# A first stage whose normalising, mixing and differences are moved ahead within the step

## The chip, the cores and the metric

The kernel runs on one core of a Trainium2 chip. The metric is the time of one execution on the device in microseconds (us), as the median of several runs. The core has five engines that run their own instruction streams and meet through semaphores: PE (TensorE, matrix products), DVE (VectorE), ACT (ScalarE), POOL (GpSimd) and SP (SyncE, which here issues the DMAs).

## The reference, cut to what matters

The input x has 4 sequences of 2048 tokens with 256 channels. The first half, to which the change belongs, is:

```
xn = layernorm(x)
q, k, v = split(xn @ w_qkv.T)              # 16 heads of 16
q, k = rope(q), rope(k)
x_prev = xn shifted by one token (zero first)
xr = mu_r * xn + (1 - mu_r) * x_prev
xk = mu_k * xn + (1 - mu_k) * x_prev
r = sigmoid(xr @ W_r.T);  k_act = relu(xk @ W_k.T) ** 2
x = x + softmax(q k.T / 4) v @ w_out.T + b_out + r * (k_act @ W_v.T)
```

The second half normalises x again and adds a recurrent attention block and a merged feed-forward block with tanh. Everything is float32.

## The kernel before, in words

The kernel has three stages, divided by a barrier of all engines (`end_phase`). The first computes q, k, v, the rotary embedding and the feed-forward part of the first half; q and k go to HBM, v stays in SBUF, x plus bias plus feed-forward goes to HBM. The second does the softmax attention of all heads. The third does the rest. The change touches the first stage only.

The first stage works on chunks of 512 tokens: 4 sequences ("turns") of 4 chunks c, 16 steps in all. The first 3 turns are a loop in which the 4 steps are written out, the last turn is written out behind it. The order of the work is written by hand: each engine has a function `step` with a fixed order, and between engines there are semaphores.

Step c in the order of each engine:

- PE: the projections qk (4 banks) and v (2), then `fk` (2) and `r` (2) from the mixed input, then the transposes of the next chunk's normalised input (`xn_transposes`, 2 banks), then `fv` (2) from k_act. It waits for `xnt_ready` (transposes evacuated), `mix_ready` (input mixed), `xn_ready` (next chunk normalised) and `kact_ready`.
- ACT: `split_hi(0)`, `split_hi(1)` (the high part of the rotated q and k), `keep_v` (2 pairs), `relu` (2), the square, `split_hi(2)`, `split_hi(3)`, `gate` (2, a tanh), then `evacuate_t` for the next chunk: it copies the transposes from PSUM to `xn_t`, copies the last token of the chunk before in front, drains and signals `xnt_ready`.
- DVE: waits until POOL has done all four `low` of the step before, then `rotate(0)` to `rotate(3)` (each a product with cos and a shuffle of PSUM), then `norm` of the next chunk, then, when the gates and the bias are there, `r_gate` (2) and `x_in` (2, the sum), then `mix` of the next chunk (4), which waits for `dif_ready`.
- POOL: adds the bias to x_in, `rotate(0)`, `rotate(1)`, `low(0)`, `rotate(2)`, `low(1)`, `rotate(3)`, `low(2)`, `low(3)`, and then `difference` of the next chunk (`x_dif` = chunk minus the same shifted by a token), which waits for `xnt_ready`. Each `rotate` is a product with sin, a drain and a sum.
- SP: loads chunk c + 3, stores four tiles of q and k as they come ready, and stores x_in.

The seven PSUM banks that carry results are handed out in the fixed order of the list `step1`, round and round. Each item is a wait of PE for the bank to be free (`claim`), and of its reader for the bank to be full (`arrived`). 14 items make a step, so each item's bank is used by the item 7 places on. Input x_in has four buffers, xn, xn_t and x_mix two each; x_dif, k_act, r_cos and r_sin are not doubled over steps.

Of the kernel before, what the change touches and what calls it, by code (L numbers as in the profile page):

```python
# [38 lines left out]
def build(nc, a, out):  # L39
# [12 lines left out]
    with top:  # L52
# [183 lines left out]
        TURNS = B - 1  # L236

        def step1(c, more):
            return ([("qk", c, j) for j in range(4)] + [("v", c, 0), ("v", c, 1), ("fk", c, 0), ("fk", c, 1),
                    ("r", c, 0), ("r", c, 1)] + [("t", c + 1, 0), ("t", c + 1, 1)] * more  # L240
                    + [("fv", c, 0), ("fv", c, 1)])

        SEG1 = {"head": [], "loop": [0, 1, 2, 3], "tail": [0, 1, 2, 3]}
        ring1 = Ring(0, [("t", 0, 0), ("t", 0, 1)], sum((step1(c, True) for c in SEG1["loop"]), []),
# [52 lines left out]
        def there(segment, c):  # L297

            return segment != "tail" or c < NC
# [235 lines left out]
        def _(pe):  # L535
# [17 lines left out]
            def by_token(banks, item, pair, stationary, weights, n_k, offset=0):  # L553

                dst = banks.claim(item)
                for i in range(2):
                    t0 = offset + (2 * pair + i) * P
                    for kt in range(n_k):
                        last = mm(dst[:, i * D:(i + 1) * D], stationary[:, kt, t0:t0 + P],
                                  weights[:, kt, :], start=(kt == 0), stop=(kt == n_k - 1))  # L560
                last.then_inc(banks.full(item), 1)
# [27 lines left out]
            def xn_transposes(banks, turn, c):  # L589
                pe.wait_ge(xn_ready, turn * NC + (c + 1))  # L590
                for ct in range(DT):
                    transposes(banks, ("t", c, ct), xn[c % 2],
                               lambda src, t: src[:, t, ct * P:(ct + 1) * P])
# [4 lines left out]
            def step(segment, turn, c):  # L598
                banks, p = Banks(pe, ring1, segment, turn), c % 2
                pe.wait_ge(xnt_ready, turn * NC + (c + 1 + OPEN))  # L600
                for j in range(4):
                    by_channel(banks, ("qk", c, j), w_qk, slice(j * P, (j + 1) * P), xn_t[p], DT, 1)
                for pair in range(2):
                    by_token(banks, ("v", c, pair), pair, xn_t[p], w_v, DT, 1)
                pe.wait_ge(mix_ready, turn * NC + (c + 1))
                for j in range(DT):
                    by_channel(banks, ("fk", c, j), wf_k, slice(j * P, (j + 1) * P), x_mix[p][:, 1], DT)
                for pair in range(2):
                    by_token(banks, ("r", c, pair), pair, x_mix[p][:, 0], wf_r, DT)
                if there(segment, c + 1):  # L610
                    xn_transposes(banks, turn, c + 1)
                pe.wait_ge(kact_ready, turn * NC + (c + 1))
                for pair in range(2):
                    by_token(banks, ("fv", c, pair), pair, k_act, wf_v, DT)
# [99 lines left out]
            banks = Banks(pe, ring3, "head", 0)  # L714
# [64 lines left out]
        def _(act):  # L779
            def copy(dst, src):  # L780
                return nc.scalar.activation(dst, src, ACT.Copy)  # L781
# [19 lines left out]
            def step(segment, turn, c):  # L801
                banks = Banks(act, ring1, segment, turn)

                def split_hi(j):
                    act.wait_ge(rot_ready, turn * (4 * NC) + (4 * c + j + 1))
                    act.wait_ge(parts_stored[j], turn * (16 * NC) + (16 * c + OPEN_DMA))
                    copy(parts[j][:, 0, :].bitcast(F32R), r_cos[j][:, :]).then_inc(hi_ready, 1)

                def keep_v(pair):
                    item = ("v", c, pair)  # L810
                    src = banks.arrived(item).rearrange("p (t h d) -> p t h d", t=2, h=H)
                    for i in range(2):
                        last = copy(v_all[:, bass.ds(turn * H, H), c * TT + 2 * pair + i, :], src[:, i])
                    last.then_inc(banks.free(item), 1)

                def relu(j):

                    item = ("fk", c, j)
                    nc.scalar.activation(k_act[:, j, :], banks.arrived(item), ACT.Relu).then_inc(banks.free(item), 1)

                def gate(pair):
                    item = ("r", c, pair)
                    nc.scalar.activation(r_gate[pair][:, :], banks.arrived(item), ACT.Tanh, scale=0.5)\
                        .then_inc(banks.free(item), 1)

                split_hi(0)
                split_hi(1)
                keep_v(0)
                keep_v(1)
                relu(0)  # L830
                relu(1)
                banks.was_read(("fk", c, 0))
                banks.was_read(("fk", c, 1))
                nc.scalar.activation(k_act[:, :, :], k_act[:, :, :], ACT.Square).then_inc(kact_ready, 1)
                split_hi(2)
                split_hi(3)
                gate(0)
                gate(1)
                act.drain().then_inc(gate_ready, 1)  # L839
                if there(segment, c + 1):  # L840
                    evacuate_t(banks, turn, c + 1)

            run_dense(act, SEG1, step)
            end_phase(act, 1)
# [43 lines left out]
            banks = Banks(act, ring3, "head", 0)  # L888
# [67 lines left out]
        def _(dve):  # L956
            v = nc.vector
# [56 lines left out]
            norm(0, 0)  # L1014
            dve.wait_ge(consts_in, 6 * 16)
            mix(0, 0)
            dve.wait_ge(tables_in, 3 * 16)

            def step(segment, turn, c):
                banks = Banks(dve, ring1, segment, turn)  # L1020

                def rotate(j):

                    item = ("qk", c, j)
                    src = banks.arrived(item)

                    v.tensor_tensor(r_cos[j][:, :], src, cos_t[:, c * CH:(c + 1) * CH], ALU.mult)
                    v.stream_shuffle(r_sin[j][:, :], src, swap).then_inc(banks.free(item), 1)  # L1028

                dve.wait_ge(lo_ready, turn * (4 * NC) + (4 * c + OPEN))  # L1030
                rotate(0)
                rotate(1)
                rotate(2)
                rotate(3)
                if there(segment, c + 1):
                    norm(turn, c + 1)

                dve.wait_ge(gate_ready, turn * NC + (c + 1))
                dve.wait_ge(bias_added, turn * NC + (c + 1))
                for pair in range(2):  # L1040
                    item = ("fv", c, pair)
                    v.scalar_tensor_tensor(r_gate[pair][:, :], r_gate[pair][:, :], 1.0, banks.arrived(item),  # L1042
                                           ALU.add, ALU.mult).then_inc(banks.free(item), 1)
                for pair in range(2):
                    dst = x_in[c][:, 2 * pair:2 * pair + 2, :].rearrange("p t d -> p (t d)")
                    banks.was_read(("fv", c, pair))
                    last = v.scalar_tensor_tensor(dst, r_gate[pair][:, :], 0.5, dst, ALU.mult, ALU.add)
                last.then_inc(x1_ready, 1)
                if there(segment, c + 1):
                    mix(turn, c + 1)  # L1050

            run_dense(dve, SEG1, step)
            end_phase(dve, 1)
# [171 lines left out]
        def _(pool):  # L1225
# [13 lines left out]
            def step(segment, turn, c):  # L1239
                banks = Banks(pool, ring1, segment, turn)  # L1240

                def rotate(j):

                    banks.was_read(("qk", c, j))
                    g_.tensor_tensor(r_sin[j][:, :], r_sin[j][:, :], sin_t[:, c * CH:(c + 1) * CH], ALU.mult)  # L1245
                    pool.drain()  # L1246
                    g_.tensor_tensor(r_cos[j][:, :], r_cos[j][:, :], r_sin[j][:, :], ALU.add).then_inc(rot_ready, 1)  # L1247

                def low(j):
                    pool.wait_ge(hi_ready, turn * (4 * NC) + (4 * c + j + 1))  # L1250
                    g_.tensor_tensor(parts[j][:, 1, :].bitcast(F32R), r_cos[j][:, :], parts[j][:, 0, :],
                                     ALU.subtract).then_inc(lo_ready, 1)

                pool.wait_ge(xn_ready, turn * NC + (c + 1))
                g_.tensor_tensor(x_in[c][:, :, :], x_in[c][:, :, :],  # L1255
                                 b_out[:, :].unsqueeze(1).to_broadcast([P, TT, D]), ALU.add).then_inc(bias_added, 1)
                rotate(0)
                rotate(1)
                low(0)
                rotate(2)  # L1260
                low(1)
                rotate(3)
                low(2)
                low(3)
                if there(segment, c + 1):
                    difference(turn, c + 1)

            run_dense(pool, SEG1, step)
            end_phase(pool, 1)
# [121 lines left out]
```

## Time and profile before

| what | value |
|---|---|
| median of 3 runs | 3710.35 us (3708.32 to 3710.77) |
| profiled execution | 3713.89 us |
| its span | 3712.1 us |
| PE busy over the span | 3455.9 us (93%) |
| DVE busy | 3324.5 us (90%) |
| ACT busy | 2565.9 us (69%) |
| POOL busy | 784.7 us (21%) |
| granted TensorE clock, mean | 0.967 |

The shares are means over three unlike stages. The first stage takes about the first 420 us of the span; in it POOL is among the busy engines, and in the second it hardly works. In the second stage PE and DVE are busy nearly all the time. In the timelines one line is one instruction, or several alike in a row ("x4"), with its start and its length in us from the start of the span; what stands in brackets is how long the engine was idle ahead of it, and what released it.

### The profile page before, as it was taken

Reading aid. Unit: us, or ns where it says so; the run is one execution under the profiler, and the core shown is the slowest. Engines: PE = TensorE matmul, PEld = TensorE weight load, DVE = VectorE, ACT = ScalarE, POOL = GpSimd, SP = SyncE. Lnnn points to the kernel's source line nnn. Section 1 sums busy time; section 2 is a strip of 40 time slices with the busy share of each in tenths; the row PEclk is TensorE's granted clock in tenths of the full one; section 3 lists DMA queues with packets and bytes.
Section 4 is the critical chain, followed back from the end, with each engine's and each line's share of the span. In section 5 each row is a group of like instructions: output and inputs, shape, how many; then the busy total and the mean of one; then the engine's idle time right before and its main releaser. Section 6 shows DMA issues by size and latency. Waiting matters only on the chain.

```text
span 3712.1 us, 81569 instructions
## 1 busy us (share of the span) xinstructions
PE 3455.9 (93%) x29136; PEld 1809.0 (49%) x29136; DVE 3324.5 (90%) x6345; ACT 2565.9 (69%) x4746; POOL 784.7 (21%) x448
## 2 busy tenths in 40 slices
PE   7988699999999999999999999999999968888885
PEld 4555344444444444444444444444444437777774
DVE  6777599999999999999999999999999827888886
ACT  2223158888888888888888888888888834334332
POOL 6778410000000000000000000000000015666665
PEclk9999779999999999999999999999999979999997
DMA  4443501121111211112111112111121021111110
GB/s 148 123 133 117 116 24 23 28 36 23 23 24 23 40 24 23 24 23 35 28 23 23 23 27 36 23 23 24 23 40 23 6 71 40 52 47 62 53 35 23
DMA packets 91915, 159.12 MB, mean 43 GB/s; under 512 B 18568, under 2 KB 54664, under 8 KB 85120
## 3 DMA queue, kind: packets, MB, share of 16 engines
q1 hardware_dynamic: 91520, 153.86, 19.2%
q8 instruction: 247, 4.05, 0.5%
q14 instruction: 148, 1.21, 0.1%
HBM read 93.01 MB, written 60.82 MB: 41 GB/s over the span
## 4 chain that ended last, share of the span: by engine, by line
PE 70%; POOL 12%; issue 9%; POOLq 4%; DVE 2%; DMA 1%; DVEq 1%; ACT 1%; SPq 0%; ACTq 0%
PE psum L653 30%; PE psum L631 20%; PE psum L640 18%; POOL o L1338 2%; POOLq L1246 2%; POOL r_cos L1247 2%; PE psum L568 1%; POOL o_lo L1308 1%; POOL x_in L1255 1%; POOL r_sin L1245 1%; POOLq L1322 1%; POOLq L1320 1%; POOL a_raw L1298 1%; DVE o L1213 1%; POOL xc L1313 1%
## 5 line engine op out<-in xcount | busy, mean ns | idle before, releaser
L1060 DVE TENSOR_REDUCE max_part<-psum 128x1 f32<-128x512 f32 x4096 | 2469.2, 677 | 54.5 <-PE psum L631 54.3
L853 ACT ACTIVATE probs<-psum 128x512 f32<-128x512 f32 x4096 | 2155.0, 598 | 324.5 <-PE psum L640 319.4
L631 PE MATMUL psum<-k_stk,q_stk 48*128 48x512 f32 x4096 | 1494.1, 456 | 44.1 <-DMA k_stk<-scratch_k 32.1
L640 PE MATMUL psum<-q_stk,k_stk 50*128 50x512 f32 x4096 | 1460.0, 451 | 0.0
L653 PE MATMUL psum<-probs,v_head 128*32 128x340 f32 (+3 forms) x16384 | 1209.9, 390 | 0.1
L631 PEld LDWEIGHTS psum<-k_stk,q_stk 48*128 48x128 f32 x4096 | 659.4, 187 | 578.1 <-issue 426.7
L640 PEld LDWEIGHTS psum<-q_stk,k_stk 50*128 50x128 f32 x4096 | 650.9, 185 | 433.7 <-ACT probs L853 382.9
L653 PEld LDWEIGHTS psum<-probs,v_head 128*32 128x32 f32 x16384 | 377.1, 109 | 464.0 <-issue 442.1
L1283 POOL COPY v_head<-v_all 128x512 f32 (+1 forms) x32 | 19.6, 614 | 2342.6 <-ACT o_head L781 2342.6
L781 ACT ACTIVATE parts<-r_cos 128x512 fp32r<-128x512 f32 x64 | 40.2, 630 | 270.1 <-POOL r_cos L1247 269.8
L549 PE MATMUL psum<-xn_t,w_qk 128*128 128x512 f32 x256 | 116.4, 608 | 24.7 <-ACTq L797 20.0
L1338 POOL TENSOR_TENSOR o<-q,state 128x512 f32<-128x512 f32 x64 | 123.8, 1963 | 23.9 <-DVE state L1209 23.9
L781 ACT ACTIVATE o_hi<-o 128x2048 fp32r<-128x2048 f32 x16 | 30.6, 1913 | 140.6 <-DVE o L1213 140.6
L929 ACT ACTIVATE v<-psum,v_bias,v_scale 128x512 f32<-128x512 f32 x64 | 49.8, 778 | 78.8 <-PE psum L568 78.8
L1213 DVE SCALAR_TENSOR_TENSOR o<-gate,o 128x2048 f32<-128x2048 f32 x16 | 66.3, 4144 | 38.1 <-POOL o L1338 38.1
L1042 DVE SCALAR_TENSOR_TENSOR r_gate<-r_gate,psum 128x512 f32<-128x512 f32 x32 | 20.6, 684 | 84.5 <-ACTq L839 78.4
L1245 POOL TENSOR_TENSOR r_sin<-r_sin,sin_t 128x512 f32<-128x512 f32 x64 | 81.5, 1274 | 63.2 <-DVE r_sin L1028 63.2
L568 PE MATMUL psum<-w_hi_out,a_hi 128*128 128x256 f32 x128 | 43.0, 336 | 55.7 <-POOL a_lo L1303 55.7
L568 PE MATMUL psum<-w_hi_o,o_hi 128*128 128x256 f32 x256 | 73.9, 289 | 20.3 <-POOL o_lo L1308 20.3
L549 PEld LDWEIGHTS psum<-xn_t,w_qk 128*128 128x128 f32 x256 | 48.1, 193 | 86.0 <-issue 64.0
L1308 POOL TENSOR_TENSOR o_lo<-o,o_hi 128x2048 fp32r<-128x2048 f32 x16 | 73.3, 4583 | 67.3 <-ACT o_hi L781 67.3
L1247 POOL TENSOR_TENSOR r_cos<-r_cos,r_sin 128x512 f32<-128x512 f32 x64 | 81.2, 1268 | 9.6 <-issue 0.9
(145 smaller groups left out, 3481.1 us busy)
## 6 DMA issues: line engine op xcount, KB each, us to landing
q_stk<-scratch_q SPq DMA_DIRECT2D x192, 128.0 KB, 5.9
k_stk<-scratch_k SPq DMA_DIRECT2D x192, 128.0 KB, 7.3
scratch_q<-parts SPq DMA_DIRECT2D x32, 512.0 KB, 3.6
scratch_k<-parts SPq DMA_DIRECT2D x32, 512.0 KB, 4.1
scratch_o<-o_head SPq DMA_DIRECT2D x256, 34.0 KB
x_in<-in_x SPq DMA_DIRECT2D x16, 512.0 KB, 3.9
scratch_x<-x_in SPq DMA_DIRECT2D x16, 512.0 KB, 2.9
a_raw<-scratch_o SPq DMA_DIRECT2D x32, 256.0 KB
```

The source lines that it names most:

```text
L549: last = mm(dst, weights[:, kt, cols], moving[:, kt, offset:offset + CH], start=(kt == 0), stop=(kt == n_k - 1))
L568: last = mm(dst, stationary(i, k).bitcast(F32R), moving(m, k).bitcast(F32R), start=(n == 0), stop=(n == len(pairs) - 1))
L631: mm(psum[:, NST + n % NMX, :], q_stk[buffer(u)][rows, q0:q0 + P].bitcast(F32R), k_stk[buffer(u)][rows, k0:k0 + 512].bitcast(F32R), start= ...
L640: mm(psum[:, n % NST, :], k_stk[buffer(j)][rows, kt * P:(kt + 1) * P].bitcast(F32R), q_stk[buffer(j)][rows, q0:q0 + 512].bitcast(F32R), st ...
L653: last = mm(psum[32 * c:32 * c + 32, 7, q0:q1], v_head[buffer(j)][:, score_head(c), kt, :], probs[kt % NP][:, c * 512 + q0:c * 512 + q1], ...
L853: nc.scalar.activation(probs[kt % NP][:, c * 512:(c + 1) * 512], psum[:, n % NST, :], ACT.Exp, scale=HD ** -0.5).then_inc(st_free[n % NST], 1)
L1060: v.tensor_reduce(max_part[g_off % 3][:, row, chunk:chunk + 1], psum[:, NST + n % NMX, :], AX.X, ALU.max)\
L1213: v.scalar_tensor_tensor(o2[:, :, :].rearrange("p j t -> p (j t)"), gate2[:, :, :].rearrange("p j t -> p (j t)"), 1.0, o2[:, :, :].rearran ...
L1245: g_.tensor_tensor(r_sin[j][:, :], r_sin[j][:, :], sin_t[:, c * CH:(c + 1) * CH], ALU.mult)
L1247: g_.tensor_tensor(r_cos[j][:, :], r_cos[j][:, :], r_sin[j][:, :], ALU.add).then_inc(rot_ready, 1)
L1308: g_.tensor_tensor(o2_lo[:, :, :].bitcast(F32R), o2[:, :, :], o2_hi[:, :, :], ALU.subtract).then_inc(o2_ready, 1)
L1338: last = g_.tensor_tensor(o2[:, j, :], q2[c % 2][:, j, :], state[c % 2][:, j, :], ALU.mult)
```

## The change

Four things are moved within the first stage; no instruction is added or dropped.

- DVE normalises two steps ahead: step c normalises chunk c + 2, and chunk 1 is normalised ahead of the first step. The mixing of the next chunk comes right behind, ahead of the gates.
- PE transposes the next chunk between v and fk; the list of banks is changed in the same way.
- ACT evacuates these transposes between `keep_v` and `relu`.
- POOL makes the difference for the next chunk between `low(1)` and `rotate(3)`.

```diff
@@ -236,9 +236,9 @@
         TURNS = B - 1
 
         def step1(c, more):
-            return ([("qk", c, j) for j in range(4)] + [("v", c, 0), ("v", c, 1), ("fk", c, 0), ("fk", c, 1),
-                    ("r", c, 0), ("r", c, 1)] + [("t", c + 1, 0), ("t", c + 1, 1)] * more
-                    + [("fv", c, 0), ("fv", c, 1)])
+            return ([("qk", c, j) for j in range(4)] + [("v", c, 0), ("v", c, 1)]
+                    + [("t", c + 1, 0), ("t", c + 1, 1)] * more
+                    + [("fk", c, 0), ("fk", c, 1), ("r", c, 0), ("r", c, 1), ("fv", c, 0), ("fv", c, 1)])
 
         SEG1 = {"head": [], "loop": [0, 1, 2, 3], "tail": [0, 1, 2, 3]}
         ring1 = Ring(0, [("t", 0, 0), ("t", 0, 1)], sum((step1(c, True) for c in SEG1["loop"]), []),
@@ -602,13 +602,13 @@
                     by_channel(banks, ("qk", c, j), w_qk, slice(j * P, (j + 1) * P), xn_t[p], DT, 1)
                 for pair in range(2):
                     by_token(banks, ("v", c, pair), pair, xn_t[p], w_v, DT, 1)
+                if there(segment, c + 1):
+                    xn_transposes(banks, turn, c + 1)
                 pe.wait_ge(mix_ready, turn * NC + (c + 1))
                 for j in range(DT):
                     by_channel(banks, ("fk", c, j), wf_k, slice(j * P, (j + 1) * P), x_mix[p][:, 1], DT)
                 for pair in range(2):
                     by_token(banks, ("r", c, pair), pair, x_mix[p][:, 0], wf_r, DT)
-                if there(segment, c + 1):
-                    xn_transposes(banks, turn, c + 1)
                 pe.wait_ge(kact_ready, turn * NC + (c + 1))
                 for pair in range(2):
                     by_token(banks, ("fv", c, pair), pair, k_act, wf_v, DT)
@@ -827,6 +827,8 @@
                 split_hi(1)
                 keep_v(0)
                 keep_v(1)
+                if there(segment, c + 1):
+                    evacuate_t(banks, turn, c + 1)
                 relu(0)
                 relu(1)
                 banks.was_read(("fk", c, 0))
@@ -837,8 +839,6 @@
                 gate(0)
                 gate(1)
                 act.drain().then_inc(gate_ready, 1)
-                if there(segment, c + 1):
-                    evacuate_t(banks, turn, c + 1)
 
             run_dense(act, SEG1, step)
             end_phase(act, 1)
@@ -1014,6 +1014,7 @@
             norm(0, 0)
             dve.wait_ge(consts_in, 6 * 16)
             mix(0, 0)
+            norm(0, 1)
             dve.wait_ge(tables_in, 3 * 16)
 
             def step(segment, turn, c):
@@ -1032,8 +1033,10 @@
                 rotate(1)
                 rotate(2)
                 rotate(3)
+                if there(segment, c + 2):
+                    norm(turn, c + 2)
                 if there(segment, c + 1):
-                    norm(turn, c + 1)
+                    mix(turn, c + 1)
 
                 dve.wait_ge(gate_ready, turn * NC + (c + 1))
                 dve.wait_ge(bias_added, turn * NC + (c + 1))
@@ -1046,8 +1049,6 @@
                     banks.was_read(("fv", c, pair))
                     last = v.scalar_tensor_tensor(dst, r_gate[pair][:, :], 0.5, dst, ALU.mult, ALU.add)
                 last.then_inc(x1_ready, 1)
-                if there(segment, c + 1):
-                    mix(turn, c + 1)
 
             run_dense(dve, SEG1, step)
             end_phase(dve, 1)
@@ -1259,11 +1260,11 @@
                 low(0)
                 rotate(2)
                 low(1)
+                if there(segment, c + 1):
+                    difference(turn, c + 1)
                 rotate(3)
                 low(2)
                 low(3)
-                if there(segment, c + 1):
-                    difference(turn, c + 1)
 
             run_dense(pool, SEG1, step)
             end_phase(pool, 1)
```

## Rows read from the trace of the kernel before

**Rows 1.** Page: the span
```profile
span 3712.1 us, 81569 instructions
```

**Rows 2.** Windows view, 100 us in the middle of the first stage (window: length, busy time per engine)
```profile
200.00:300.00 100.00, 87.53 (x320) 57.06 (x319) 76.51 (x180) 31.13 (x64) 80.49 (x56) 1.00 0.42 126
```

**Rows 3.** Waits view, 0 to 420 us (who waited for whom: total us, times, longest)
```profile
DVE r_gate L1042 <- ACTq L839: 78.4, 15, 11.2
...
POOL r_sin L1245 <- DVE r_sin L1028: 63.2, 16, 5.1
```

**Rows 4.** Timeline of POOL, one step (start us, length us, line, operation, idle before)
```profile
193.41 2.41 POOL L1234 TENSOR_TENSOR x_dif<-xn_t 128x1024 f32<-128x1024 f32 x1 [0.57 <-ACTq L797]
195.78 2.79 POOL L1255 TENSOR_TENSOR x_in<-x_in,b_out 128x1024 f32<-128x1024 f32 x1
202.44 1.27 POOL L1245 TENSOR_TENSOR r_sin<-r_sin,sin_t 128x512 f32<-128x512 f32 x1 [3.87 <-DVE r_sin L1028]
...
212.83 1.27 POOL L1245 TENSOR_TENSOR r_sin<-r_sin,sin_t 128x512 f32<-128x512 f32 x1
214.24 1.26 POOL L1247 TENSOR_TENSOR r_cos<-r_cos,r_sin 128x512 f32<-128x512 f32 x1
215.46 2.50 POOL L1251 TENSOR_TENSOR parts<-r_cos,parts 128x512 fp32r<-128x512 f32 x2
218.53 2.41 POOL L1234 TENSOR_TENSOR x_dif<-xn_t 128x1024 f32<-128x1024 f32 x1 [0.57 <-ACTq L797]
```

**Rows 5.** Timeline of DVE, same step (193.99: the second of the two at 193.39)
```profile
193.39 2.98 DVE L1047 SCALAR_TENSOR_TENSOR x_in<-r_gate,x_in 128x512 f32<-128x512 f32 x2
193.99 2.38 DVE L1047 SCALAR_TENSOR_TENSOR x_in<-r_gate,x_in 128x512 f32<-128x512 f32 x1
196.29 2.83 DVE L1010 SCALAR_TENSOR_TENSOR x_mix<-x_dif,mu,xn_t 128x512 f32<-128x512 f32 x1
...
201.03 0.68 DVE L1027 TENSOR_TENSOR r_cos<-psum,cos_t 128x512 f32<-128x512 f32 x1
...
205.95 1.39 DVE L983 BATCH_NORM_STATS2 stats<-x_in 128x6 f32<-128x256 f32 x4
...
210.87 1.66 DVE L990 SCALAR_TENSOR_TENSOR xn<-x_in,mv,psum 128x256 f32<-128x256 f32 x4
217.30 1.28 DVE L1042 SCALAR_TENSOR_TENSOR r_gate<-r_gate,psum 128x512 f32<-128x512 f32 x2 [4.78 <-ACTq L839]
```

**Rows 6.** Timeline of POOL, first and last step
```profile
25.48 1.27 POOL L1245 TENSOR_TENSOR r_sin<-r_sin,sin_t 128x512 f32<-128x512 f32 x1 [3.87 <-DVE r_sin L1028]
...
403.22 1.27 POOL L1245 TENSOR_TENSOR r_sin<-r_sin,sin_t 128x512 f32<-128x512 f32 x1 [3.87 <-DVE r_sin L1028]
```

**Rows 7.** One-line view of L1234 and L1255 (length ns: shortest/median/longest)
```profile
L1234 POOL TENSOR_TENSOR x_dif<-xn_t x16: 1892/2410/2412, 17.3 to 394.3; 128x1024 f32<-128x1024 f32 x16
...
L1255 POOL TENSOR_TENSOR x_in<-x_in,b_out x16: 2338/2787/2791, 19.3 to 396.6; 128x1024 f32<-128x1024 f32 x16
```

**Rows 8.** Timeline of ACT, the same step
```profile
209.39 1.11 ACT L819 ACTIVATE k_act<-psum 128x512 f32<-128x512 f32 x2
210.59 1.06 ACT L834 ACTIVATE k_act<-k_act 128x1024 f32<-128x1024 f32 x1
...
215.54 0.63 ACT L781 ACTIVATE parts<-r_cos 128x512 fp32r<-128x512 f32 x1 [3.24 <-POOL r_cos L1247]
...
217.25 1.09 ACT L781 ACTIVATE xn_t<-psum 128x512 f32<-128x512 f32 x2
```

**Rows 9.** Timeline of PE, the same step
```profile
193.39 7.14 PE L549 MATMUL psum<-xn_t,w_qk 128*128 128x512 f32 x16 [1.48 <-ACTq L797]
...
203.82 3.60 PE L549 MATMUL psum<-x_mix,wf_k 128*128 128x512 f32 x8
...
212.58 1.09 PE L542 MATMUL psum<-ident,xn 128*128 128x128 f32 x8 [1.71 <-DVE xn L990]
213.51 3.62 PE L559 MATMUL psum<-wf_v,k_act 128*128 128x256 f32 x16
```

## The prediction

> **What bounds the kernel now.** The profiled execution took 3713.89 us, of which the span is 3712.1 us [rows 1]. All edits lie in the first stage: 16 steps (4 sequences of 4 chunks), over at about 420 us. I read that stage first in the windows view: no engine is full in it [rows 2]. In 100 us PE is busy 87.5, POOL 80.5, DVE 76.5, so the steps are held by a loop of waits. The waits view names its two joints [rows 3]: POOL waits 63.2 us in 16 steps for DVE's first shuffle, and DVE waits 78.4 us for ACT's gates. Then I laid one step out from the timelines, POOL's first.
>
> In that timeline [rows 4] the reader is to see one step, from the r_sin multiply of rotate(0) at 202.44: four rotations and two lows up to 212.83, the fourth rotation, the last two lows until 217.96, then x_dif, then the bias add x_in, then 3.87 us idle. DVE's timeline [rows 5] closes the loop: r_gate starts at 217.30, because ACT can make the gates only behind split_hi(3), which needs POOL's fourth r_cos; behind r_gate stand x_in (2 instructions), mix (4) and rotate(0), and only then can POOL start the next step. So three things are strung together that need not be: x_dif and mix behind the transposes' evacuation, the evacuation behind the gates, the rotations behind mix. The period is (403.22 - 25.48)/15 = 25.18 us [rows 6].
>
> **A limit that the change runs into.** DVE's second x_in instruction starts at 193.99 and ends at 196.37, while the first took 2.98 - 2.38 = 0.60 [rows 5]. It ends 0.55 us after POOL's x_dif (193.41 + 2.41 = 195.82 [rows 4]). The first mix ends at 199.12, again 0.55 us behind POOL's x_in (198.57). POOL is held too: x_dif takes 1.89 at the shortest and 2.41 as a rule, x_in 2.34 and 2.79 [rows 7]. I read this as follows: a DVE instruction that reads two tensors of SBUF and a POOL tensor_tensor exclude each other, and where both wait at the end of a POOL instruction DVE comes first (at 195.82 x_in of DVE ran, and POOL's x_in ended 2.20 us after it, 0.14 less than its 2.34). A pair in turn thus costs 0.55 for DVE, then 1.13 (1.27 - 0.14) for a POOL instruction of 512 columns. Only mix and x_in are such instructions on DVE; rotations, r_gate and normalising read PSUM or one tensor, and run beside POOL undisturbed.
>
> The Trainium skill says the same in "SBUF — State Buffer", section "Who interferes with whom": a Vector instruction with two SBUF inputs contends with a GpSimd one that reads SBUF, and the second to issue blocks fully; its summary advises to run such pairs off the critical path. That speaks against this change, which puts all four mix instructions beside a busy POOL. With the rule the step comes out as below; without it, as rival A.
>
> **The change part by part.** Time 0 is the r_sin multiply of rotate(0).
>
> - POOL's part until the third rotation and low(1) is untouched: 212.83 - 202.44 = 10.39.
> - Difference ahead of rotate(3): POOL now waits there for the evacuation of the next transposes, with rotate(3), low(2), low(3) queued behind. ACT evacuates where relu began: 209.39 [rows 8], 6.95 on this clock. It takes 1.28 (217.25 to 218.53, where x_dif starts [rows 4]), so it is ready at 8.2, 2.2 us ahead of need. x_dif: 10.39 to 12.28 (1.89, DVE being in its normalising). If the cover went, rotate(3) and all behind it would be late by the excess.
> - Evacuation ahead of relu: relu and square move by 1.28. Square ended at 211.65, now 212.93, or 10.5. PE's fv waits for it, and relu itself is not late for anything else.
> - Norm two steps ahead: DVE's order is now rotations, norm(c+2), mix(c+1), gates. Norm takes 210.87 + 1.66 - 205.95 = 6.58 as before and ends at 10.1, so mix waits about 2.3 us for x_dif. Its input chunk was asked for one step earlier on SP, whose queue keeps its order; no DMA is added or moved. Its wait on the evacuation refers to a step that is over.
> - Mix ahead of the gates, beside POOL: mix 1 gets its signal when POOL has already gone into r_sin of rotate(3) (12.24 to 13.51). Turns follow: mix 1 ends 14.06, r_cos 15.19, mix 2 15.74, low(2) 16.87, mix 3 17.42, low(3) 18.55, mix 4 19.10, and the next bias add 19.10 + 2.20 = 21.30. Undisturbed POOL would get there at 10.39 + 1.85 + 5.13 + 2.34 = 19.71; the turns cost it 1.6. Bounds: 0 (no exclusion) to 4 x 0.60 = 2.4.
> - Gates: split_hi(3) to gate_ready is 217.30 - 215.54 = 1.76 behind r_cos (15.19 + 0.1), so 17.1, no longer late. r_gate 19.1 to 20.3. x_in 1 finds POOL in its bias add, ends 21.30 + 0.55 = 21.85; x_in 2 22.45. Bounds for this pair: 1.2 if POOL is idle to 1.2 + 2.2 if the whole add stands ahead; here 2.1.
> - Rotate(0) of the next step starts at 22.37, POOL's r_sin 202.44 - 201.03 = 1.41 later: 23.78. The wait on all four lows (18.55) is long over.
>
> So the new step is 23.8 us, and what is late next is x_in and rotate(0) at the end of DVE's row. POOL still idles 2.5 us.
>
> PE has room: qk and v 203.82 - 193.39 = 10.43, transposes 0.93, fk, r and fv at most 3.62 each, 22.2 us in all [rows 9]. fv runs 10.6 to 14.2, qk and v to 24.6, or 0.9 in the next step, transposes to 1.8 (their input, norm, was done a step before; their bank is the one that shuffle(0) freed at 0), fk to 5.4, r to 9.0, and fv waits again for 10.6. Behind the transposes' wait stand fk, r and fv; their slack is 1.6 us. The banks of the next v and transposes that r_gate frees (19.7 and 20.3) come before PE asks.
>
> The head pays. norm(0, 1) now stands ahead of the first rotation, behind mix(0, 0); its chunk is asked for before the weights that this mix waits for. POOL's first r_sin, at 25.48 [rows 6], moves by 6.58, to 32.1. Nothing hides it, since POOL waits for that rotation. The last step has no norm, mix or difference in either kernel and keeps its length, as do the later stages.
>
> **Sum.** 15 intervals x (25.18 - 23.78) = 21.0 won, 6.6 lost at the head: 14.4 us. Profiled execution 3713.89 - 14.4 = 3699.5; against the median of the runs, 3.5 us lower, 3710.35 - 14.4 = 3696.0. With a step of 23.4 to 24.2 (half of the price of the turns either way, and semaphore delays) it is 3690 to 3702.
>
> **Rivals.**
>
> A. The exclusion costs POOL nothing in the new order. Then mix is over at 15.0, x_in at about 19, POOL could repeat in some 20.5, and PE's 22.2 becomes the step: 15 x 2.98 - 6.6 = 38 us, 3672. For it: 2.5 us of POOL are idle anyhow. Against it: the two stretched instructions of [rows 5]. 6%.
>
> B. Slower: POOL keeps the port when its next instruction is queued, and DVE gets in only at its gaps. Mix 1 enters at the drain between r_sin and r_cos (14.06), the others wait until the bias add is over at 20.0; then mix to 21.8, r_gate to 23.0, x_in to 24.2, POOL's r_sin at 25.6. 15 x 0.42 + 6.6 = 13 us more, 3723. It decides at a step of 25.18 - 6.6/15 = 24.74. Against it: at 195.82 DVE came first. For it: only one shape of that contest is seen. 11%.
>
> C. The step stays at 25.2 because the new waits in mid-step replace the old: PE's transposes stand behind a bank that rotate(0) frees, ACT's relu and square behind the transposes, POOL's rotate(3) behind the evacuation. It needs the slack of 1.6 to 2.2 us to be gone by a delay of another 1.4. Only the head is left: 3717. 11%.
>
> **How the numbers follow.** The forecast has 72%. A change of 0.2% (7.4 us: 3702.9 to 3717.8) is about what a measurement of this kernel can tell from none. Of the forecast 5 points fall inside it. Faster 67 + 6 = 73%, within 16% (5 + 11), slower 11%. The range 3684 to 3718 leaves out A and B, 17%; the likeliest's own is 3690 to 3702.
>
> **What would show it.** POOL's r_sin of rotate(0) every 23.8 us and first at 32; low(2) and low(3) 1.7 us apart instead of 1.24; mix instructions of 1.7 us each; DVE never waiting for ACT's gates; x_dif at 1.89 us, straight behind low(1); POOL's idle time before r_sin near 2.5 us; PE waiting for k_act. I am wrong if low(2), low(3) and the bias add run without gaps while mix waits (B), if x_dif waits for ACT (C), or if PE never waits (A).

## The result and the profile after

The changed kernel takes 3696.3 us (median of 12 runs, 3691.7 to 3703.2) against 3710.6 us before (12 runs, 3708.2 to 3717.1). The ratio is 0.996 with a 95% interval of 0.9951 to 0.9969: 14 us or 0.4% less. 3696.0 us had been forecast. The profiled execution took 3697.0 us with a span of 3695.2.

The first fence shows the r_sin of POOL that opens the first step, and the one that opens the last, in the changed kernel, to be held against [rows 6].

```profile
32.40 1.28 POOL L1246 TENSOR_TENSOR r_sin<-r_sin,sin_t 128x512 f32<-128x512 f32 x1 [10.81 <-DVE r_sin L1029]
...
389.57 1.27 POOL L1246 TENSOR_TENSOR r_sin<-r_sin,sin_t 128x512 f32<-128x512 f32 x1 [2.48 <-DVE r_sin L1029]
```

From 32.40 to 389.57 there are 15 steps of 23.81 us; before, 25.18. The last step begins 13.65 us earlier than the 403.22 of before. The last x_in of the stage ends at 406.81 (405.52 + 1.29) instead of 420.47 (419.19 + 1.28), 13.7 us earlier. The span shrank by 16.9 us in all; the 3.2 us that are left came about behind the first stage, where nothing was changed. From this x_in to its end the span took between 3285.2 and 3297.3 us in the profiled executions of the twelve kernels of this document, so what an edit gives is read more sharply from the stage than from the whole time.

POOL's timeline of one step, as in [rows 4]:

```profile
199.26 1.27 POOL L1246 TENSOR_TENSOR r_sin<-r_sin,sin_t 128x512 f32<-128x512 f32 x1 [2.48 <-DVE r_sin L1029]
...
209.66 1.89 POOL L1235 TENSOR_TENSOR x_dif<-xn_t 128x1024 f32<-128x1024 f32 x1
211.51 1.26 POOL L1246 TENSOR_TENSOR r_sin<-r_sin,sin_t 128x512 f32<-128x512 f32 x1
212.91 1.53 POOL L1248 TENSOR_TENSOR r_cos<-r_cos,r_sin 128x512 f32<-128x512 f32 x1
214.40 3.39 POOL L1252 TENSOR_TENSOR parts<-r_cos,parts 128x512 fp32r<-128x512 f32 x2
217.76 2.80 POOL L1256 TENSOR_TENSOR x_in<-x_in,b_out 128x1024 f32<-128x1024 f32 x1
223.04 1.27 POOL L1246 TENSOR_TENSOR r_sin<-r_sin,sin_t 128x512 f32<-128x512 f32 x1 [2.48 <-DVE r_sin L1029]
```

x_dif now follows low(1) without a gap and takes 1.89 us instead of 2.41. Behind r_sin of the fourth rotation r_cos is longer (1.53 instead of 1.26), and so are the two lows (3.39 together where they were 2.50); the bias add takes 2.80, as long as before, where 2.34 is its shortest [rows 7]. The idle time ahead of the next r_sin is 2.48 us where it was 3.87.

DVE's timeline of the same step, to be held against [rows 5]:

```profile
211.58 6.77 DVE L1010 SCALAR_TENSOR_TENSOR x_mix<-x_dif,mu,xn_t 128x512 f32<-128x512 f32 x4 [2.22 <-POOL x_dif L1235]
218.27 1.27 DVE L1045 SCALAR_TENSOR_TENSOR r_gate<-r_gate,psum 128x512 f32<-128x512 f32 x2
219.46 2.25 DVE L1050 SCALAR_TENSOR_TENSOR x_in<-r_gate,x_in 128x512 f32<-128x512 f32 x2
221.63 0.68 DVE L1028 TENSOR_TENSOR r_cos<-psum,cos_t 128x512 f32<-128x512 f32 x1
```

The four mix instructions take 6.77 us, 1.69 each: DVE is held by POOL in each of them, and POOL by DVE. r_gate follows them without an idle time, where it had waited 4.78 us for ACT. x_in takes 2.25, of which 1.0 is the wait for POOL's bias add (217.76 + 2.80 = 220.56; x_in 1 ends some 0.55 later). DVE's next rotation starts at 221.63, and 1.41 later POOL starts the next step.

The waits view from 0 to 405 us (total us, times, longest), to be held against [rows 3]:

```profile
POOL r_sin L1246 <- DVE r_sin L1029: 48.1, 16, 10.8
...
DVE x_mix L1010 <- POOL x_dif L1235: 39.2, 15, 8.7
PE psum L559 <- ACT k_act L836: 31.3, 16, 2.0
...
DVE r_gate L1045 <- ACTq L841: 11.1, 1, 11.1
```

DVE waits for the gates once, in the last step, instead of 15 times. It waits 2.2 us a step for x_dif instead. POOL waits for no other engine from its first r_sin to the end of the bias add (199.26 to 220.56), and x_in of DVE waits for that end: this row of POOL, with x_in and a rotation behind it, is now the step. PE now waits for k_act, 2.0 us in a step: that is its slack.

### The profile page after: what moved, and what is told of

It is laid out like the page before. It is cut to its first block, busy times and chain, and to the rows that moved or that the text cites. A ratio compares the mean times of both kernels' runs of the same rounds, so it can differ in the third digit from the quotient of the medians.

```text
span 3695.2 us, 81560 instructions
## 1 busy us (share of the span) xinstructions
PE 3448.8 (93%) x29136; PEld 1805.2 (49%) x29136; DVE 3346.2 (91%) x6345; ACT 2563.6 (69%) x4746; POOL 795.3 (22%) x448
## 4 chain that ended last, share of the span: by engine, by line
PE 70%; POOL 12%; issue 9%; POOLq 5%; DVE 2%; DMA 1%; DVEq 1%; ACT 1%; SPq 0%; ACTq 0%
PE psum L653 30%; PE psum L631 20%; PE psum L640 18%; POOLq L1247 3%; POOL o L1339 2%; PE psum L568 1%; POOL r_cos L1248 1%; POOL o_lo L1309 1%; POOL x_in L1256 1%; POOL parts L1252 1%; POOL r_sin L1246 1%; POOLq L1323 1%; POOLq L1321 1%; POOL a_raw L1299 1%; POOL x_dif L1235 1%
## 5 line engine op out<-in xcount | busy, mean ns | idle before, releaser
L1010 DVE SCALAR_TENSOR_TENSOR x_mix<-x_dif,mu,xn_t 128x512 f32<-128x512 f32 x64 | 106.0, 1714 | 45.2 <-POOL x_dif L1235 39.2
L1252 POOL TENSOR_TENSOR parts<-r_cos,parts 128x512 fp32r<-128x512 f32 x64 | 94.0, 1478 | 0.0
L559 PE MATMUL psum<-wf_v,k_act 128*128 128x256 f32 x256 | 59.5, 385 | 31.3 <-ACT k_act L836 31.3
```

## The experiments

Each kernel is the changed one with the edit shown, timed in turns with the kernel before. "Step" is the mean distance of POOL's first r_sin instructions over 14 steps in the profiled execution, worked out from that kernel's timeline. The experiments were timed in three rounds, in which the kernel before took 3710.3, 3713.6 and 3712.7 us (medians), so kernels of different rounds are compared by their ratios and steps.

| kernel | first r_sin | step | median us | ratio to before (95%) |
|---|---|---|---|---|
| before | 25.48 | 25.19 | 3710.6 | 1 |
| changed | 32.40 | 23.82 | 3696.3 | 0.9960 (0.9951 to 0.9969) |
| chunk 1 normalised early | 29.37 | 23.82 | 3695.7 | 0.9954 (0.9940 to 0.9967) |
| x_in from PSUM, with drains | 32.48 | 23.45 | 3694.0 | 0.9954 (0.9939 to 0.9968) |
| x_in from PSUM, no drains | 32.29 | 22.85 | 3681.0 | 0.9915 (0.9898 to 0.9931) |
| mix from PSUM | 30.68 | 22.22 | 3677.2 | 0.9908 (0.9895 to 0.9921) |
| all three | 29.51 | 21.40 | 3663.2 | 0.9869 (0.9855 to 0.9884) |
| all three, no drains | 29.57 | 21.37 | 3665.2 | 0.9873 (0.9857 to 0.9890) |
| the same, weights first | 26.80 | 21.37 | 3659.5 | 0.9858 (0.9841 to 0.9874) |
| mix behind the gates | 32.48 | 24.85 | 3716.2 | 1.0007 (0.9998 to 1.0017) |
| difference last | 32.31 | 25.97 | 3727.1 | 1.0036 (1.0022 to 1.0050) |
| normalising one ahead | 25.34 | 28.04 | 3755.3 | 1.0120 (1.0103 to 1.0137) |

### Is the exclusion of DVE and POOL what the step pays?

The theory is that DVE instructions with two tensors in SBUF and POOL's instructions exclude each other, and that this makes the step 23.8 and not the 21.5 of PE. The rival: these instructions are long for another reason, or the chain is closed elsewhere. Two kernels take the second SBUF tensor away and leave the number and size of these instructions as they were; what they add are drains on DVE.

x_in first. r_gate leaves its product in the PSUM bank of fv:

```diff
                     item = ("fv", c, pair)
-                    v.scalar_tensor_tensor(r_gate[pair][:, :], r_gate[pair][:, :], 1.0, banks.arrived(item),
-                                           ALU.add, ALU.mult).then_inc(banks.free(item), 1)
+                    fv = banks.arrived(item)
+                    v.scalar_tensor_tensor(fv, r_gate[pair][:, :], 1.0, fv, ALU.add, ALU.mult)
+                dve.drain()
                 for pair in range(2):
...
-                    last = v.scalar_tensor_tensor(dst, r_gate[pair][:, :], 0.5, dst, ALU.mult, ALU.add)
-                last.then_inc(x1_ready, 1)
+                    v.scalar_tensor_tensor(dst, banks.arrived(("fv", c, pair)), 0.5, dst,
+                                           ALU.mult, ALU.add).then_inc(banks.free(("fv", c, pair)), 1)
+                dve.drain().then_inc(x1_ready, 1)
```

> r_gate writes its product into the PSUM bank of fv instead of SBUF, so the sum x_in reads one tensor from PSUM and one from SBUF. Theory (two SBUF inputs on DVE and a POOL tensor_tensor exclude each other): x_in 1 no longer waits for POOL's bias add, the pair takes 1.3 us instead of 2.25, the add still waits for mix 4; the step becomes 22.9 us and the time falls by 15 x 0.9 = 13 us, to about 3683. Rival (the instruction is long for another reason, or the chain is closed elsewhere): step 23.8, time 3696.

DVE's timeline of that kernel, from r_gate to the next rotation:

```profile
215.89 1.28 DVE L1046 SCALAR_TENSOR_TENSOR psum<-r_gate,psum 128x512 f32<-128x512 f32 x2
217.25 1.29 DVE L1050 SCALAR_TENSOR_TENSOR x_in<-psum,x_in 128x512 f32<-128x512 f32 x2
219.23 0.69 DVE L1028 TENSOR_TENSOR r_cos<-psum,cos_t 128x512 f32<-128x512 f32 x1 [0.70 <-issue]
```

The pair takes 1.29 us instead of 2.25, though POOL's bias add runs beside it: the exclusion is gone with the second SBUF tensor. But only 0.4 us of the 0.9 reach the step, and the time is 3694.0 us where 3683 was expected, because the next rotation starts 0.70 us after x_in for "issue", which is no wait for another engine. Its steps are near 23.35 in most cases and 23.8 in two. The edit had brought in two drains, and the next kernel takes them out again: a semaphore keeps the order of r_gate and x_in, and SP waits for the banks of fv.

```diff
+                    v.scalar_tensor_tensor(fv, r_gate[pair][:, :], 1.0, fv, ALU.add, ALU.mult).then_inc(gated, 1)
...
+                    dve.wait_ge(gated, turn * (2 * NC) + (2 * c + pair + 1))
...
-                sp.wait_ge(x1_ready, turn * NC + (c + 1))
+                for pair in range(2):
+                    Banks(sp, ring1, segment, turn).was_read(("fv", c, pair))
```

> As the run with x_in from PSUM, but without its two drains: the order of the two instructions is kept by a semaphore, and SP waits for the banks of fv. That run gave a step of 23.35 to 23.8 where 22.9 was expected, with 0.27 to 0.70 us of DVE idle between x_in and rotate(0). If the drains are the cause: step 22.9, time 3683. If another wait holds rotate(0): step 23.3 again, 3690.

```profile
211.47 1.28 DVE L1047 SCALAR_TENSOR_TENSOR psum<-r_gate,psum 128x512 f32<-128x512 f32 x2
212.67 1.27 DVE L1051 SCALAR_TENSOR_TENSOR x_in<-psum,x_in 128x512 f32<-128x512 f32 x2
213.87 0.67 DVE L1029 TENSOR_TENSOR r_cos<-psum,cos_t 128x512 f32<-128x512 f32 x1
```

This is DVE's timeline again, with x_in 1.27 and no idle time behind it. The step is 22.85, and the time 3681.0 us, both as expected if the drains are the cause.

Mix next. The same value is worked out as difference times (mu - 1) plus the chunk itself, which still lies in the PSUM banks of its transposes:

```diff
-                    copy(xn_t[p][:, ct, 1:CH + 1], banks.arrived(item)).then_inc(banks.free(item), 1)
+                    copy(xn_t[p][:, ct, 1:CH + 1], banks.arrived(item))
...
-                        last = v.scalar_tensor_tensor(x_mix[p][:, which, ct, :], x_dif[:, ct, :], mu[:, which, ct:ct + 1],
-                                                      xn_t[p][:, ct, 0:CH], ALU.mult, ALU.add)
-                last.then_inc(mix_ready, 1)
...
+                        last = v.scalar_tensor_tensor(x_mix[p][:, which, ct, :], x_dif[:, ct, :],
+                                                      mu_less[:, which, ct:ct + 1], banks.arrived(item),
+                                                      ALU.mult, ALU.add)
+                    last.then_inc(banks.free(item), 1)
+                dve.drain().then_inc(mix_ready, 1)
```

> The mixing is computed as difference x (mu - 1) + the chunk itself, and the chunk is read from the PSUM banks of its transposes instead of xn_t; these banks are held until mix is done. Theory: the four mix instructions run at 0.65 us each beside POOL (2.7 in all instead of 6.8), low(2) and low(3) are 1.23 us long again; x_in still waits for the bias add, r_sin comes at 22.2. The second fv bank is free only at 15, which makes PE's row of 21.8 us start later but not longer. Step 22.2, time down by 15 x 1.6 = 24 us, to about 3672; if the held banks stall PE, the step is longer than that. Rival (no exclusion): mix as long as before, step 23.8 or more by the held banks.

DVE's timeline, and POOL's behind it, in the same step:

```profile
198.67 2.72 DVE L1012 SCALAR_TENSOR_TENSOR x_mix<-x_dif,mu_less,psum 128x512 f32<-128x512 f32 x4 [2.24 <-POOL x_dif L1241]
203.08 1.28 DVE L1051 SCALAR_TENSOR_TENSOR r_gate<-r_gate,psum 128x512 f32<-128x512 f32 x2 [1.69 <-ACTq L842]
204.28 2.93 DVE L1056 SCALAR_TENSOR_TENSOR x_in<-r_gate,x_in 128x512 f32<-128x512 f32 x2
```

```profile
198.60 1.26 POOL L1252 TENSOR_TENSOR r_sin<-r_sin,sin_t 128x512 f32<-128x512 f32 x1
200.01 1.27 POOL L1254 TENSOR_TENSOR r_cos<-r_cos,r_sin 128x512 f32<-128x512 f32 x1
201.24 2.52 POOL L1258 TENSOR_TENSOR parts<-r_cos,parts 128x512 fp32r<-128x512 f32 x2
203.69 2.37 POOL L1262 TENSOR_TENSOR x_in<-x_in,b_out 128x1024 f32<-128x1024 f32 x1
```

Mix takes 2.72 us instead of 6.77, beside POOL's r_sin, r_cos and lows, which are back at their undisturbed 1.26, 1.27 and 2.52. What is late now is the gates (1.69 us of idle time ahead of r_gate), and x_in is long again, because the bias add has begun 0.59 us ahead of it. The step is the 22.2 that was expected. The median fell by 19 us instead of 24, but the last x_in of the stage ends at 381.22 (379.93 + 1.29) instead of 406.81, 25.6 us earlier. What is missing must lie behind the first stage, where nothing was changed.

So the theory stands: take away the second SBUF tensor and the long instruction is short, on both engines. That reading PSUM is merely faster is ruled out by the run with mix behind the gates, below: with both tensors in SBUF and POOL idle the four mix instructions take 2.73 us, and 6.77 beside a busy POOL.

### What would the order give without the exclusion?

Two kernels join three edits: x_in from PSUM (in the first with its drains, in the second without them), mix from PSUM, and chunk 1 normalised early, whose diff stands below under the price at the head.

> The three edits together: chunk 1 normalised early, x_in and mix read PSUM. Theory: no DVE instruction contends with POOL any more; DVE could repeat in 20.6, POOL in 19.7 plus a wait, and PE's own work of about 21.8 us becomes the step, with POOL waiting for the rotations: 15 x 2.0 + 6 = 36 us less than the changed kernel, about 3660. Rival (the held banks close a longer loop through PE, fv and mix): step 22.5 to 23.5, 3670 to 3685.

> The run with all three edits, with x_in kept in order by a semaphore as in the run without drains. There, PE had no wait left and its row of 21.5 us was the step, although DVE still lost 0.3 to 0.7 us to a drain. Theory (PE is the bound now): step 21.5 again, time within 4 us of that run's 3663. Rival (the drains are still on the path): step 21.1 or less, 3656.

The times are 3663.2 us with the drains of x_in and 3665.2 without, both near what was expected; a drain in mix stays in both. The step is 21.40 with and 21.37 without: here these drains are off the path. PE's timeline of the kernel without drains shows why, one step from the first line to the last:

```profile
128.00 3.62 PE L561 MATMUL psum<-wf_v,k_act 128*128 128x256 f32 x16
131.45 7.04 PE L551 MATMUL psum<-xn_t,w_qk 128*128 128x512 f32 x16
138.33 3.61 PE L561 MATMUL psum<-w_v,xn_t 128*128 128x256 f32 x16
141.78 1.04 PE L544 MATMUL psum<-ident,xn 128*128 128x128 f32 x8
142.65 3.60 PE L551 MATMUL psum<-x_mix,wf_k 128*128 128x512 f32 x8
146.09 3.62 PE L561 MATMUL psum<-wf_r,x_mix 128*128 128x256 f32 x16
149.54 0.81 PE L561 MATMUL psum<-wf_v,k_act 128*128 128x256 f32 x3
```

From 128.00 to 149.54 are 21.54 us without an idle time. The windows view has PE, the first number behind the length, busy 100.00 of 100 us, where it was 87.5 of 100 before [rows 2]:

```profile
100.00:200.00 100.00, 100.00 (x370) 67.14 (x369) 73.89 (x204) 36.73 (x74) 88.46 (x65) 1.00 0.50 147
```

The first steps of these kernels are shorter than PE's row, because PE had started ahead (in the one without drains its qk starts at 19.90, DVE's first rotation at 28.15). The last kernel adds an order of SP's loads, the last weight and chunk 1 ahead of the rotary tables:

```diff
             load_weight(wf_r, "wf_r")
-            sp.dma_start(cos_t[:, :], a["cos"]).then_inc(tables_in, 16)
-            sp.dma_start(sin_t[:, :], a["sin"]).then_inc(tables_in, 16)
+            load_weight(wf_v, "wf_v")
             load(0, 1)
             sp.dma_start(b_out[:, :], a["b_out"].partition_broadcast(P)).then_inc(tables_in, 16)
-            load_weight(wf_v, "wf_v")
+            sp.dma_start(cos_t[:, :], a["cos"]).then_inc(tables_in, 16)
+            sp.dma_start(sin_t[:, :], a["sin"]).then_inc(tables_in, 16)
```

> As the run before, and SP asks for the last weight and for chunk 1 ahead of the rotary tables. Theory (PE bounds every step, so its start counts): the last weight lands at about 13 to 15 instead of 19.7, PE begins qk at about 17.3, when the first evacuation ends, instead of 20.1, and the whole stage ends some 3 us earlier: time 3 us under the run before. The first rotation needs the tables, which now land at about 24; its step is not due before 26. Rival (the tables or the first steps on DVE hold the start): POOL's first r_sin at 29 or later and no gain.

PE begins at 17.42 instead of 19.90, and all that follows is 2.8 us earlier, up to the stage's last x_in. At 3659.5 us this is the fastest kernel here, 1.4% under the kernel before. The intervals of its ratio and of that of the kernel ahead of it overlap, though all four of its runs (3655.1 to 3661.6) lie below all four of that one (3662.6 to 3666.4). Of the 5.6 us between the medians the trace shows 2.8 in the first stage.

### What does each move bring?

Undoing one move at a time shows what the others are worth without it. Three were undone; the early transposes with their early evacuation were not undone by themselves, so what they bring alone is not shown. Mix back behind x_in:

```diff
-                if there(segment, c + 1):
-                    mix(turn, c + 1)
                 dve.wait_ge(gate_ready, turn * NC + (c + 1))
...
                 last.then_inc(x1_ready, 1)
+                if there(segment, c + 1):
+                    mix(turn, c + 1)
```

> Of the four moves one is undone: DVE mixes behind the gates and x_in again; normalising, transposes and difference stay early. Theory: the mixing runs beside an idle POOL at 0.65 us each, and low(2), low(3) and the bias add are undisturbed, but gates (16.7), x_in (behind the bias add, to 20.9), mix (to 23.4) and rotate(0) stand in a row: step 24.8 us, 1.0 more than the changed kernel, time about 3711, as before the change. Rival (the turns with POOL cost more than mixing early gives): step below 23.8.

```profile
198.52 1.29 DVE L1043 SCALAR_TENSOR_TENSOR r_gate<-r_gate,psum 128x512 f32<-128x512 f32 x2 [6.70 <-ACTq L841]
199.72 2.92 DVE L1048 SCALAR_TENSOR_TENSOR x_in<-r_gate,x_in 128x512 f32<-128x512 f32 x2
202.57 2.73 DVE L1010 SCALAR_TENSOR_TENSOR x_mix<-x_dif,mu,xn_t 128x512 f32<-128x512 f32 x4
205.22 0.68 DVE L1028 TENSOR_TENSOR r_cos<-psum,cos_t 128x512 f32<-128x512 f32 x1
```

DVE's timeline from the gates to the next rotation: mix takes 2.73 us, since POOL is idle, but it stands between x_in and the rotation. Against the kernel before nothing is won (ratio 1.0007): the 0.34 us that a step gains, 5 us in all, go to the head, which costs 7. Mixing in turn with POOL costs 4 us more on DVE and is still the better place, because it lies in a time in which DVE would wait for the gates.

The difference back to the end of POOL's step:

```diff
-                if there(segment, c + 1):
-                    difference(turn, c + 1)
                 rotate(3)
                 low(2)
                 low(3)
+                if there(segment, c + 1):
+                    difference(turn, c + 1)
```

> POOL's difference goes back behind low(3); the rest stays. Theory: mix starts at 17.5 instead of 12.4, its first instruction waits for the bias add (20.3), the rest, gates, x_in and rotate(0) follow with POOL idle: step 25.9 us, time 3696 + 15 x 2.1 = 3728. Rival (early difference matters little because the turns are saved): step 24.5 or less.

```profile
205.72 4.81 DVE L1010 SCALAR_TENSOR_TENSOR x_mix<-x_dif,mu,xn_t 128x512 f32<-128x512 f32 x4 [7.42 <-POOL x_dif L1235]
```

DVE idles 7.42 us for x_dif instead of 2.2, and the first mix waits for the bias add as well (4.81 for four). The step is 25.97 and the time 3727 us, as expected.

Normalising one step ahead, as before the change, with all the rest moved:

```diff
-            norm(0, 1)
...
-                if there(segment, c + 2):
-                    norm(turn, c + 2)
+                if there(segment, c + 1):
+                    norm(turn, c + 1)
```

> Another move undone: DVE normalises chunk c + 1 in step c and not before the first step. Theory: the transposes wait on PE for norm until 10.2, the evacuation ends at 12.5, and x_dif, which was due at 10.4, is 2.1 us late with all behind it: step 25.9 us, first r_sin at 25.5, time 3696 + 15 x 2.1 - 6.6 = 3721, slower than before the change. Rival (normalising two ahead is not needed, since x_dif has slack elsewhere): step 23.8, time 3690.

PE's timeline of that kernel, from the transposes on:

```profile
204.19 1.97 PE L542 MATMUL psum<-ident,xn 128*128 128x128 f32 x8 [4.45 <-DVE xn L990]
205.96 4.19 PE L549 MATMUL psum<-x_mix,wf_k 128*128 128x512 f32 x8
209.98 3.62 PE L559 MATMUL psum<-wf_r,x_mix 128*128 128x256 f32 x16
213.43 3.62 PE L559 MATMUL psum<-wf_v,k_act 128*128 128x256 f32 x16
216.88 7.04 PE L549 MATMUL psum<-xn_t,w_qk 128*128 128x512 f32 x16
```

The direction was right and the size was not: the step is 28.0, not 25.9, and the time 3755 us, not 3721. What was expected had only POOL's delay in it. The trace shows a loop through PE: transposes at 204.19, then fk, r, fv, qk in a row up to 223.92 (216.88 + 7.04), the fourth rotation waits for the last of qk, norm takes 6.6 us behind it, and only then can the next transposes run, at 231.82, 27.6 us after the first. Part of this is PE's clock. PE is 4.45 us idle ahead of the transposes, and behind that idle time the granted clock, the third number from the end in the windows view, is 0.61 of the full 2.4 GHz, so that much of the stretch ran at the lower level, 1.2 GHz:

```profile
204.00:208.00 4.00, 3.81 (x12) 2.79 (x13) 0.14 (x1) 1.29 (x3) 1.01 (x1) 0.61 0.43 131
```

Transposes and fk take 5.79 us (204.19 to 209.98), where they take 4.31 in the changed kernel (199.98 to 204.29). By an estimate from these rows the lower clock costs the loop 1.5 us.

So the early moves belong together: the early transposes and difference need the chunk normalised a step before, and the early mixing needs the early difference.

### The price at the head

```diff
             norm(0, 0)
+            norm(0, 1)
             dve.wait_ge(consts_in, 6 * 16)
             mix(0, 0)
-            norm(0, 1)
```

> Chunk 1 is normalised ahead of the first mixing instead of behind it, beside the 6.0 us in which DVE waits for a weight. Theory (the 6.6 us of the head are on the path and are not hidden in the changed kernel): POOL's first r_sin falls from 32.4 to about 26, the step stays 23.8 us, the time falls by about 6 us, to 3690. If the chunk is not there yet at 13.5 us, less. Rival (the head's delay is absorbed by later steps): the first r_sin falls, but the steps behind it lengthen or the end does not move; time within 1 us of the changed kernel's 3696.

DVE's timeline at the head, first of the changed kernel, then of this one:

```profile
19.59 4.54 DVE L1010 SCALAR_TENSOR_TENSOR x_mix<-x_dif,mu,xn_t 128x512 f32<-128x512 f32 x4 [6.03 <-DMA wf_v<-in_wf_v]
24.05 1.39 DVE L983 BATCH_NORM_STATS2 stats<-x_in 128x6 f32<-128x256 f32 x4
```

```profile
18.39 1.41 DVE L983 BATCH_NORM_STATS2 stats<-x_in 128x6 f32<-128x256 f32 x4 [4.94 <-DMA x_in<-in_x]
...
25.31 2.73 DVE L1010 SCALAR_TENSOR_TENSOR x_mix<-x_dif,mu,xn_t 128x512 f32<-128x512 f32 x4
27.96 0.68 DVE L1028 TENSOR_TENSOR r_cos<-psum,cos_t 128x512 f32<-128x512 f32 x1
```

The timeline shows what the expectation had left open: chunk 1 is there only at 18.39, after 4.94 us of waiting. That is 1.2 us ahead of 19.59, where the changed kernel starts to mix, so of the 7.0 us of normalising only 1.2 are hidden. Another 1.8 us come from the mix itself: in the changed kernel it takes 4.54 us, because POOL's bias add runs from 19.25 to 21.59, and here 2.73 with POOL idle. So the first r_sin comes at 29.37 and not at 26; the steps behind it are unchanged, and the whole row of steps moves by 3.0 us. The times of the runs (3695.7 and 3696.3) do not tell 3 us apart; the trace does.

## Why the prediction was right or wrong

- The bound of the step. The loop through gates, x_in, mix and rotate(0) was read rightly from [rows 3 to 5]: with the mixing put back into it, the step is 24.85 us again and nothing of the gain in time is left.
- The turns of DVE and POOL. Forecast: mix from 12.4 to 19.1, low(3) to 18.6, bias add to 21.3 on the step's clock. Measured from 199.26: mix from 12.3 to 19.1 (211.58 to 218.35), the lows to 18.5, the bias add to 21.3. That DVE comes first when both wait was inferred from one contest of the kernel before. In the new order it held for mix 2, 3 and 4, which run between r_cos, the two lows and the bias add; mix 1 came in at POOL's drain between r_sin and r_cos.
- x_in. Forecast 2.15 us, measured 2.25; the next r_sin at 23.78, measured 23.78. That x_in waits for the bias add, and that this wait lies in the loop, is shown by the run without x_in's second SBUF tensor: 22.85, or 0.97 less. The turns of mix lie in the loop as well: without them the step is 22.22.
- The slacks. The evacuation ends at 207.41 or 8.2 as forecast, and x_dif starts at 10.40. PE waits 2.0 us for k_act, where 1.6 had been worked out: the lengths in [rows 9] that were added up overlap, as each group starts 0.17 us before the one ahead of it ends.
- The head, forecast 32.1, came to 32.4. The term was 0.3 too small: norm behind mix takes 7.0 us (24.05 to 31.07), not the 6.58 of [rows 5], with 0.52 us of idle time in its middle that the timeline puts down to "issue". Over the whole sum, 15 x 1.37 - 6.9 = 13.6 us came about where 14.4 had been worked out: 0.3 of the difference is the head, and the rest the steps, which are 23.81 in the mean, since those at the turn of a sequence are longer (24.12, 23.87 and 23.85). That the median hit the forecast within 0.3 us is luck: the single runs of the changed kernel lie between 3691.7 and 3703.2. The step and the head are what bear the prediction out.
- Rival A, that the exclusion costs nothing, is refuted by mix and the lows. What it said of the bound behind it holds: without the exclusion PE's row is the step, 21.5 us where 22.2 had been worked out. Rival B is refuted by the shape of the lows (1.7 us each), rival C by x_dif, which waits for ACT only at the head.

The Trainium skill, "SBUF — State Buffer", section "Summary: rules for kernel authors", advises for such pairs: "Schedule whichever is off the critical path". The prediction took this as speaking against the change; it can also be read as a choice of which of the two may wait. In these runs the place of mixing beside a busy POOL is 1.0 us a step better than the place beside an idle one (23.82 against 24.85), because of the chain that the second closes.

## What to carry to other kernels

Where engines share the work of a step, read the order of each engine as a loop and ask which instruction stands between the wait and the release; moving it into a time in which its engine waits anyway can pay even where it then runs at less than half its speed. Look for instructions of DVE whose length jumps beside POOL: giving one operand from PSUM shortened the step by 0.97 us (x_in) and 1.60 us (mix) here, where the change of order brought 1.37. When work is drawn a step ahead, count what the first step pays, and look when its data arrive before counting on a wait to hide it.

## What the runs showed that was not expected

Three things. First, an instruction of four elements seems to wait for POOL too. In the last kernel DVE makes mu - 1 from SBUF to SBUF while POOL's bias add runs; DVE's line and POOL's:

```profile
20.38 1.72 DVE L1022 TENSOR_SCALAR mu_less<-mu 128x4 f32<-128x4 f32 x1
```

```profile
19.72 2.35 POOL L1263 TENSOR_TENSOR x_in<-x_in,b_out 128x1024 f32<-128x1024 f32 x1 [0.47 <-DMA sin_t<-in_sin]
```

It takes 1.72 us, to 22.10, which is the end of the bias add (22.07); in the kernel ahead of it, with POOL idle, the same instruction takes 0.16. This is one case, and its evidence is that the two end together. By it an instruction with a single SBUF tensor is not always free of POOL; the prediction had named only those with two. The Trainium skill, "SBUF — State Buffer", section "Who interferes with whom", says that tensor_scalar can enter a mode that takes both of DVE's ports and can then contend with GpSimd. The wait in this trace agrees with that; which mode the instruction ran in the trace does not show. Second, two drains on DVE, around the two x_in instructions, made the step 0.6 us longer than a semaphore in their place (23.45 against 22.85), almost two thirds of what the edit wins without them. Third, the length of a DVE instruction in the trace holds its wait for POOL: mix takes 1.69 us in a turn, but ends 0.55 us after POOL's instruction, which is no more than it takes undisturbed (2.73 us for four). No idle time shows there, so a busy share of DVE of 86.6 in 100 us (before: 76.5 [rows 2]) is for the most part not more work done. By an estimate from the steps, 76.5 x 25.18 / 23.81 = 80.9, the shorter step accounts for 4 of the 10. That row of the changed kernel's windows view:

```profile
200.00:300.00 100.00, 92.04 (x340) 60.29 (x339) 86.62 (x196) 31.54 (x66) 87.41 (x61) 1.00 0.44 133
```
